# Two edge blocks for each step of the source-ordered passes of a graph network, their products accumulated in PSUM

### Which function is being tuned?

```python
h = relu(layernorm(x))                       # before each layer
# layer 0: edge_row = src, edge_col = dst
support = h @ W0
h1 = segment_sum(w[:, None] * support[dst], src, 6250)          # into src
h2 = segment_sum(w[:, None] * h1[dst], src, 6250)               # into src
x = x + relu(hop_w[0] * h1 + hop_w[1] * h2 + h)
# layer 1: three times, into dst
agg = segment_sum(h[src], dst, 6250) * inv_deg
h = relu_but_last(h @ W_self + agg @ W_neigh + bias)
# layer 2: into src, with 1 / sqrt(degree) of both ends
agg = segment_sum(wd[:, None] * h[dst], src, 6250)
x = x + leaky(agg @ W + b)
# layer 3: 16 relations, into dst
msg = (h @ W_rel)[edge_type, src] * weight * sigmoid(gate)
x = x + relu(segment_sum(msg, dst, 6250))
```

### What was edited?

In passes 0, 1 and 5 a step is two neighbouring blocks and a node tile. TensorE multiplies both blocks with their one-hot matrices; the second product accumulates onto the first in PSUM, and VectorE adds the pair's sum once. A group is still eight blocks, now four steps. A pair that crosses a tile's border is taken again for the next tile, so that these passes have 110 groups instead of 104. The group's four sums lie in one half of PSUM, and the next group's four in the other, so that TensorE waits for the adds of the group before last. The tables of steps of the source order are worked out for pairs, and the semaphore counts follow. The other passes keep their steps.

```diff
+S_GROUPS = -(-(2 * (-(-CHUNKS // 2) + TILES - 1)) // GROUP)
+SRC_PASSES = (0, 1, 5)
...
+def groups_in(l):
+    return S_GROUPS if l in SRC_PASSES else GROUPS
+def groups_before(l):
+    return sum(groups_in(m) for m in range(l))
+def adds_before(l):
+    return sum(groups_in(m) * (HALF if m in SRC_PASSES else GROUP) for m in range(l))
 
 
...
                     step(nc.vector.tensor_copy(begin_i, begin[:, 1:TILES]))
-                    step(nc.vector.tensor_scalar(begin_i, begin_i, 7, None, ALU.logical_shift_right))
+                    step(nc.vector.tensor_scalar(begin_i, begin_i, 8, None, ALU.logical_shift_right))
                     step(nc.vector.tensor_tensor(first_step, begin_i, tnum, ALU.add))
+                    step(nc.vector.tensor_scalar(first_step, first_step, 2.0, None, ALU.mult))
...
-                step(nc.vector.tensor_tensor(step_chunk[k], snum, step_tile, ALU.subtract))
+                step(nc.vector.scalar_tensor_tensor(step_chunk[k], step_tile, -2.0 if k else -1.0, snum, ALU.mult, ALU.add))
...
-                step(nc.vector.tensor_tensor(step_int, snum, last_tile, ALU.add))
-                step(nc.vector.tensor_scalar(step_int, step_int, 2, None, ALU.logical_shift_right))
-                step(nc.vector.tensor_scalar(chunk_free, step_int, 1.0, float(2 * GROUPS), ALU.add, ALU.min))
+                if k == 0:
+                    step(nc.vector.tensor_tensor(step_int, snum, last_tile, ALU.add))
+                else:
+
+                    step(nc.vector.tensor_scalar(last_tile, last_tile, 0.5, None, ALU.subtract))
+                    step(nc.vector.scalar_tensor_tensor(step_int, snum, 0.5, last_tile, ALU.mult, ALU.add))
+                step(nc.vector.tensor_scalar(step_int, step_int, 1 if k else 2, None, ALU.logical_shift_right))
+                step(nc.vector.tensor_scalar(chunk_free, step_int, 1.0, float(2 * (S_GROUPS if k else GROUPS)), ALU.add,
+                                             ALU.min))
...
-            with act.Fori(0, GROUPS // 2) as i:
+            with act.Fori(0, S_GROUPS // 2) as i:
                 for k in range(2):
                     src_keys(2 * i + k)
...
-                row = tile_row[1 if key is S_key else 0]
+                pairs = l in SRC_PASSES
+                row = tile_row[1 if pairs else 0]
+                adds = HALF if pairs else GROUP
...
                 def group(g, k, last):
                     if not last:
-                        hot(g + 1, 1 - k, LAP + l * GROUPS + g)
-                    if l == 1:
+                        hot(g + 1, 1 - k, LAP + groups_before(l) + g)
+                    if l == 1 and not (isinstance(g, int) and g >= GROUPS):
                         count(g)
                     dve.load(tiles_r, row[0:1, ds(GROUP * g, GROUP)])
                     for h in range(2):
-                        dve.wait_ge(half_sums, 2 * (LAP + l * GROUPS + g) + h + 1)
-                        for j in range(h * HALF, (h + 1) * HALF):
-                            t = dve.snap(tiles_r[j], min_val=0, max_val=TILES - 1)
-                            dve.wait_ge(added, GROUP + l * STEPS + GROUP * g + j)
+                        dve.wait_ge(half_sums, 2 * (LAP + groups_before(l) + g) + h + 1)
+                        for m in range(h * adds // 2, (h + 1) * adds // 2):
+                            t = dve.snap(tiles_r[m * GROUP // adds], min_val=0, max_val=TILES - 1)
+                            dve.wait_ge(added, GROUP + adds_before(l) + adds * g + m)
                             a = tile(into, t)
-                            nc.vector.tensor_tensor(a, a, ps_sum[:, j:j + 1, :], ALU.add).then_inc(added, 1)
+                            of = HALF * k + m if pairs else m
+                            nc.vector.tensor_tensor(a, a, ps_sum[:, of:of + 1, :], ALU.add).then_inc(added, 1)
                 def pair(it, i, c):
                     group(2 * it, 0, False)
-                    group(2 * it + 1, 1, isinstance(it, int) and it == GROUPS // 2 - 1)
+                    group(2 * it + 1, 1, isinstance(it, int) and it == groups_in(l) // 2 - 1)
...
-                n = 1 if l in (0, 1, 5) else 0
+                pairs = l in SRC_PASSES
+                n = 1 if pairs else 0
...
                         for h in range(2):
-                            pe.wait_ge(hots, l * GROUPS + g + 1)
-                            pe.wait_ge(added, l * STEPS + GROUP * g + HALF * (h + 1))
+                            pe.wait_ge(hots, groups_before(l) + g + 1)
+                            if pairs:
+                                pe.wait_ge(added, adds_before(l) + HALF * g + 2 * (h + 1))
+                            else:
+                                pe.wait_ge(added, adds_before(l) + GROUP * g + HALF * (h + 1))
                             for j in range(h * HALF, (h + 1) * HALF):
                                 slot = pe.snap(slots_r[j], min_val=0, max_val=LAP * GROUP - 1)
-                                ins = nc.tensor.matmul(ps_sum[:, j:j + 1, :], onehot[:, GROUP * (k % 2) + j, :],
-                                                       ring[:, ds(slot, 1), 0:D], start=True, stop=True)
+                                of = HALF * (k % 2) + j // 2 if pairs else j
+                                ins = nc.tensor.matmul(ps_sum[:, of:of + 1, :], onehot[:, GROUP * (k % 2) + j, :],
+                                                       ring[:, ds(slot, 1), 0:D], start=not (pairs and j % 2),
+                                                       stop=not pairs or j % 2 == 1)
                             ins.then_inc(half_sums, 1)
-                        if l == 1:
+                        if l == 1 and not (isinstance(g, int) and g >= GROUPS):
                             pe.wait_ge(hist_hots, g + 1)
...
```

More of the change, by code:

```diff
@@ L94, in walk, with walk_pairs @@
         iteration(it, it // 2, it % 2)
-def walk_pairs(eng, pair, steps=None, do=None, pair_first=False, between=False):
+def walk_pairs(eng, pair, pairs, steps=None, do=None, pair_first=False, between=False):
     def iteration(it, i, c):
@@ L109, in iteration @@
             pair(it, i, c)
-    head, tail = (6, TILES - 1) if steps else (0, GROUPS // 2 - 2)
+    head, tail = (6, TILES - 1) if steps else (0, (pairs - 2) // 2 * 2)
     for it in range(head):
@@ L115, in walk_pairs @@
             iteration(2 * i + c, i, c)
-    for it in range(tail, GROUPS // 2):
+    for it in range(tail, pairs):
         iteration(it, it // 2, it % 2)
     if steps:
-        it = GROUPS // 2
+        it = pairs
         steps.iteration(eng, do, it, it // 2, it % 2)
@@ L448, in sorted_rows @@
                         sums_done = sp.value_load(free_row[1][:, ds(GROUP * LAP * (i - 1) + GROUP * (k + 1) - 1, 1)],
-                                                  min_val=1, max_val=2 * GROUPS)
+                                                  min_val=1, max_val=2 * S_GROUPS)
                         sp.wait_ge(half_sums, 2 * LAP + sums_done)
@@ L469, in _ @@
             sorted_rows(CHUNK_GROUPS // LAP, range(CHUNK_GROUPS % LAP))
-            sp.wait_ge(added, GROUP + STEPS)
+            sp.wait_ge(added, GROUP + adds_before(1))
             sp.dma_start(tables[1].rearrange("(t p) d -> p t d", p=P), acc[:, :, :]).then_inc(hop_table_out, 16)
@@ L629, in groups @@
                         if isinstance(i, int) and i < 1:
-                            act.wait_ge(half_sums, 2 * (LAP + l * GROUPS))
+                            act.wait_ge(half_sums, 2 * (LAP + groups_before(l)))
                         else:
                             sums_done = act.value_load(done[:, ds(GROUP * LAP * (i - 1) + GROUP * (k + 1) - 1, 1)],
-                                                       min_val=1, max_val=2 * GROUPS)
-                            act.wait_ge(half_sums, 2 * (LAP + l * GROUPS) + sums_done)
+                                                       min_val=1, max_val=2 * groups_in(l))
+                            act.wait_ge(half_sums, 2 * (LAP + groups_before(l)) + sums_done)
                         nc.scalar.copy(stage[:, GROUP * k:GROUP * (k + 1)],
@@ L733, in _ @@
             stage_indices(S_idx, 5)
-            act.wait_ge(half_sums, 2 * (LAP + 6 * GROUPS))
-            act.wait_ge(added, GROUP + 6 * STEPS)
+            act.wait_ge(half_sums, 2 * (LAP + groups_before(6)))
+            act.wait_ge(added, GROUP + adds_before(6))
             for group_in, lo, hi in ((weights_in[4], 0, 2), (rel_weights_in, 2, RELS)):
@@ L1196, in sums @@
                     small(nc.vector.tensor_copy(iota_ps, iota[:, :]))
-                hot(0, 0, LAP + l * GROUPS)
+                hot(0, 0, LAP + groups_before(l))
                 if l in own_products:
                     Q = own_products[l]
-                    walk_pairs(dve, pair, Q.v, dict(fetch=fetch(Q), self=own(Q, l - 2)))
+                    walk_pairs(dve, pair, groups_in(l) // 2, Q.v, dict(fetch=fetch(Q), self=own(Q, l - 2)))
                 else:
-                    walk_pairs(dve, pair)
```

(19 more changed lines are left out.)

### Where does the old version spend its time?

One profiled execution on the slowest core, in us unless ns is written; L12 is line 12 of the kernel. 1 busy time (PEld: TensorE's weight loads), 2 busy tenths in 40 slices (PEclk: granted clock), 3 DMA queues, 4 the chain that ended last, 5 costly groups with the idle time before them and its releaser, 6 DMA issues. The chain is left out here.

```text
span 9028.1 us, 122770 instructions
## 1 busy us (share of the span) xinstructions
PE 5697.3 (63%) x21099; PEld 4139.9 (46%) x21100; DVE 5025.8 (56%) x10261; ACT 2174.0 (24%) x5885; POOL 5355.8 (59%) x5953
## 2 busy tenths in 40 slices
PE   6666657656666665565555655552556599976565
PEld 4444435444454444454444544442444444444444
DVE  7656657777888555544455455546444433334445
ACT  2555543323333300011000200001000044433333
POOL 0577750037776577766777577774777700037776
PEclk9988889988877888888888888886777799987767
DMA  2222236653333333333333333333333343433333
GB/s 60 90 106 106 106 131 188 194 168 105 105 105 95 119 105 105 105 99 105 105 105 105 99 105 105 105 105 110 105 105 105 103 139 135 136 119 105 105 105 116
DMA packets 569595, 1019.45 MB, mean 113 GB/s; under 512 B 106357, under 2 KB 393772, under 8 KB 569508
## 3 DMA queue, kind: packets, MB, share of 16 engines
q0 software_dynamic: 263648, 723.34, 26.5%
q1 hardware_dynamic: 294676, 288.31, 9.8%
q10 hardware_dynamic: 11184, 6.83, 0.3%
HBM read 757.50 MB, written 260.58 MB: 113 GB/s over the span
## 5 line engine op out<-in xcount | busy, mean ns | idle before, releaser
L1485 PE MATMUL ps_sum<-ring,onehot 128*128 x11648 | 3759.9, 491 | 2750.4 <-SPq L420 1422.1
L1485 PEld LDWEIGHTS ps_sum<-ring,onehot 128*128 128x128 f32 x11648 | 2858.7, 253 | 3621.2 <-issue 3072.6
L852 POOL DMA_INDIRECT ring<-table,stage x3920 | 3707.9, 946 | 1267.0 <-issue 1153.4
L1186 DVE TENSOR_TENSOR acc<-acc,ps_sum 128x256 f32 x4992 | 2097.6, 420 | 2626.5 <-PE ps_sum L1485 2024.5
L824 POOL DMA_INDIRECT by_src<-ring,stage x784 | 760.7, 970 | 349.1 <-issue 237.5
L852 POOL DMA_INDIRECT ring<-rel_table,stage x784 | 741.0, 945 | 280.0 <-issue 274.8
L635 ACT COPY stage<-D_idx 128x8 int32 (+1 forms) x294 | 57.2, 197 | 2827.3 <-PE ps_sum L1485 2825.7
L1390 PE MATMUL ps_sum<-ring,nhT 128*128 128x512 f32 x1568 | 711.5, 597 | 0.6
L867 POOL COPY acc<-zeros 128x256 f32 (+1 forms) x245 | 103.7, 424 | 1004.2 <-ACT nodes L746 706.9
L1437 PE MATMUL ps_sum<-acc,keep 128*128 x1664 | 502.6, 456 | 283.1 <-DVE keep L1102 282.1
L1092 DVE TENSOR_TENSOR onehot<-ps_M,D_key 128x1024 f32<-128x1024 f32 x520 | 631.5, 1215 | 6.0 <-issue 5.4
(11 more groups left out here) (183 smaller groups left out, 3839.4 us busy)
## 6 DMA issues: line engine op xcount, KB each, us to landing
ring<-by_src SPq DMA_DIRECT2D x98, 1056.0 KB, 5.3
rel_table<-onehot SPq DMA_DIRECT2D x392, 256.0 KB, 2.1
ring<-table,stage POOLq DMA_INDIRECT x3920
table<-nt SPq DMA_DIRECT2D x196, 128.0 KB, 1.7
by_src<-ring,stage POOLq DMA_INDIRECT x784, 2.4
ring<-rel_table,stage POOLq DMA_INDIRECT x784
acc<-in_x_dram SPq DMA_DIRECT2D x12, 896.0 KB
hD<-nodes SPq DMA_DIRECT2D x49, 128.0 KB, 1.7
```

What stands on the lines that cost most here:

```text
L852: nc.gpsimd.indirect_dma_start(out=ring[:, slot, 0:D], out_offset=None, in_=table, in_offset=bass.IndirectOffsetOnAxis(ap=stage[:, slot:sl ...
L1186: nc.vector.tensor_tensor(a, a, ps_sum[:, j:j + 1, :], ALU.add).then_inc(added, 1)
L1485: ins = nc.tensor.matmul(ps_sum[:, j:j + 1, :], onehot[:, GROUP * (k % 2) + j, :], ring[:, ds(slot, 1), 0:D], start=True, stop=True)
```

### How long did it take before?

| what | value |
| --- | --- |
| time, median of 3 runs | 9030.26 us |
| time of the profiled execution | 9029.91 us |
| its span | 9028.1 us |
| TensorE matmul busy | 5697.3 us (63%) |
| VectorE busy | 5025.8 us (56%) |
| ScalarE busy | 2174.0 us (24%) |
| GpSimd busy | 5355.8 us (59%) |
| gathers of L852, 3920 + 784 | 3707.9 + 741.0 us |
| products of L1485, 11648 records | 3759.9 us |
| adds of L1186, 4992 into acc, 832 into keep | 2097.6 + 349.2 us |

### Did it help?

The edit saved 1.1% of the run time.

The changed kernel takes 8928.81 us (median of 4 runs, 8927.0 to 8930.44) against 9030.19 us for the kernel before on the same chip: a ratio of 0.9888, with a 95% interval of 0.9876 to 0.9899. The span of the profiled execution went from 9028.1 to 8926.0 us, 102.1 us less.

What follows compares the result with a forecast made beforehand. The prediction took VectorE's queue to bound pass 0 before, ScalarE's keys after, and gathers passes 1 and 5. Pass 0: 484 us plus some 20 us gives 505, against about 580; this 75 us gain gives 8955 us, range 8915 to 8990.

Steps and rivals of the forecast that it cites:

- Passes 1 and 5 are paced by GpSimd's gathers: Passes 1 and 5: 80 gathers in every 100 us set the pace, so fewer VectorE adds give back almost nothing.
- VectorE's queue sets the pace of pass 0: Pass 0 before the change: eight adds in 4.35 us, then a 1.23 us comparison, together about 5.5 us a group.
- ScalarE's keys become the limit: Pass 0 after the change: keys of two groups start 4.37 us apart; 110 groups at 4.4 us are 484 us.
- Pass 0 after the change: Pass 0 of the changed kernel: 484 us for 110 groups plus some 20 us, forecast as 505 us.
- Pass 0 before the change: Pass 0 of the old kernel: 104 groups at about 5.5 us take about 575 us, taken as about 580.
- 20 us for stalls: Pass 0 after the change: some 20 us added because four slots, a faster consumer and the kept rows' load cause delays.
- the ring: Pass 0: rows land, fields are copied, keys made and blocks multiplied before one of four slots is free again.
- The gain of 75 us: Pass 0 falls from about 580 to 505 us, while the other passes stay.
- TensorE's own need: Pass 0 after the change: two halves of 1.99 us, 4.0 us a group, without waiting for the adds just ahead.
- The strongest way to the other side: Pass 0: ring or keys already set the pace, 110 groups take 630 us, kernel 9080 us; chance of slower 0.04.

### Why was the prediction right, and where a term was too small?

The main cause, stated outright: in pass 0, the one changed pass that is not paced by gathers, VectorE spent 5.42 to 5.81 us on a group, eight adds (4.35 us) and a comparison (1.23 us), and TensorE waited for it. With four adds (2.10 us) that queue fits under ScalarE's 4.45 us for the keys of a group. 110 groups, nearly all at that pace, took 506.5 us where 104 had taken 599.9, and these 93.4 us are nine tenths of the 102.1 us by which the span fell. With the new tables but eight adds in pass 0 the pass took 621.1 us and the kernel 9042.91 us, slower than the 9027.44 us of the kernel before on that chip; with four adds but no alternation in PSUM the pass took 519.4 us.

The predicted time was 8955 us, with a range of 8915 to 8990; 8928.81 us lies in it, 26 us under the likeliest time. The steps:

- Passes 1 and 5 are paced by GpSimd's gathers and give back almost nothing. This held. GpSimd stays at 75.6 us busy in 100 with 80 gathers, although VectorE's load in pass 1 fell from 85 to 70 us. What came there came behind the last gather: 4.6 us in pass 1 and 1.1 us in pass 5. In pass 1 a counting of 3.3 us had stood there between the adds of the last two groups; the counting still goes with 104 groups, so it now ends six groups before the pass does, and only four adds are left behind the last rows. The prediction had no term for it.
- VectorE's queue sets the pace of pass 0. This held: with the eight adds put back the gain was gone, and with ScalarE's keys made lighter in the kernel before, pass 0 went only from 599.9 to 590.8 us.
- ScalarE's keys become the limit, at 4.4 us a group. This held at 4.45 us. With one of the keys' two register loads and its arithmetic left out of the changed kernel, pass 0 fell to 445.7 us, the median group to 3.66 us, and the kernel to 8862.97 us. That the size came so close is in part luck: it was read from a single interval of 4.37 us, which ended 1.76 us after a field copy, while keys that wait for no rows start 4.25 and 4.65 us apart in turn.
- Pass 0 after the change: 505 us forecast, 506.5 measured. 110 groups at 4.45 us are 490 of them, and the rest is mainly one halt, 12.6 us longer than a group.
- Pass 0 before the change: "about 580" was the term that was mis-sized; it took 599.9 us. I multiplied the steady group, 5.5 us, by 104, which gives 575 us, and left out three things. ScalarE halts for some 15 us when the kept rows (6272 KB) are loaded in the same stretch, which makes one group 10 us longer; that this load causes the halt is read from the timing alone. The last group's products and adds run on for 10.3 us after the last comparison's start, 5 us more than a steady group. The other 9 or so went when ScalarE's keys were made lighter in the kernel before. For the pass after the change I did allow 20 us for stalls and called them the price of the ring's slots and a faster consumer. The halt stands in both: the longest wait of the field copies for a load is 21.1 us before and after. The gain of 75 us was therefore 18 us short in pass 0; the rest of the 26 us is mostly the two drains.
- The step that named TensorE's own need as two halves of 1.99 us was a little high: without a wait between the halves a group's eight products took 3.72 us.
- The strongest way to the other side, a pass 0 of 630 us, was that the round of the ring's slots (load, field copy, keys, products) or ScalarE's keys already set the pace before the change. For the keys, the two kernels with lighter keys tell against it: 9 us gained before the change, 61 us after. For the ring, the change itself does: with the same ring pass 0 fell from 599.9 to 506.5 us, and with eight adds it stayed at 621.1. The ring was near, though. At the pace of the lighter keys after the change, 16 groups waited for rows until 4.5 to 6.3 us after the keys before them.

The trace has 420 ns on average for the 128x256 adds, in the kernel before and after. The Trainium skill, "VectorE: DVE Perf Modes", section "The TRN2 errata — SBUF-src ops pay a fixed extra latency per instruction", gives a float32 `tensor_tensor` add of N elements as (N+151)/0.96 ns; for 256 elements that is an estimate of 424 ns, of which 157 ns do not depend on N. The trace agrees within 1%. By that estimate, adding up in PSUM first saves whole instructions, fixed part and all.

### What carries over to other kernels?

When several products go to the same place, let TensorE add them up in PSUM and bring out one sum: that pays where the engine that brings them out sets the pace, 93.4 us in one pass here, and gave 5.7 us in the two passes paced by gathers. So look for the passes in which it does. Before you size the gain, find the engine that comes next, and read its own pace where its data lay ready: here it capped the gain at 4.45 us a group though VectorE's queue had fallen further. Idle time called "issue" is not all the engine's own: see how long after the last arrival it ends. Take a stage's length of before from its first and last instruction, not from steady pace times count: stalls that stand in both versions must be in both terms or in neither.

### What did the runs show of the hardware that was not expected?

ScalarE's keys cost more in issue than in work. The eight activations on 128 single elements take 1.9 to 2.0 us of a group, and between two groups the engine stands 2.3 to 2.6 us in "issue" though nothing is waited for. Leaving out one load of eight registers and the arithmetic on it brought that down to 1.65 to 1.95 us, and, with the 0.2 us that the activations lost, the keys of a group from 4.45 to 3.55 us on average where rows lay ready. The same part shows behind a field copy: the keys that wait for one start 1.76 us after its end with both loads, and 1.06 us with one. Pass 0 lost 60.8 us of the 99 us that 0.9 us in each of 110 groups would be, as TensorE's 3.72 us a group and the ring came next. An engine that is busy 45 us in 100 can thus be the one that sets the pace.
